# Two units evicted at once, one more tile scaled by ScalarE, and the diagonal and the gathers placed elsewhere in a graph network kernel

### What does this kernel compute?

```python
h = relu(layernorm(x))
# layer 0: two hypergraph convolutions, each  D_inv * A @ (B_inv * A^T @ (h @ W)) + b, relu between
x = x + L0(h, [src, dst])
h = relu(layernorm(x))
# layer 1, per edge: e = silu(silu([h[src], h[dst], weight] @ eW1 + eb1) @ eW2 + eb2)
agg = segment_sum(e, src)
x = x + silu([h, agg] @ nW1 + nb1) @ nW2 + nb2
```

### Which lines change?

ScalarE now evicts the units 1 and 2, 3 and 4, ... with one instruction each, from a PSUM tile of two banks into two neighbouring places of `RB`, which is one tensor now (unit 49 goes alone); its row sums are of the pair. `sums` runs five units behind `counts` rather than three. ScalarE scales three tiles of a group and VectorE two (`AT`). GpSimd makes the diagonal's operands after group 2 of its turn, not after group 7. In the edge network each of the six gathers of a pair waits for its own sixth of the pair before, where all six waited for the end of the pair before that.

```diff
@@ -21,7 +21,7 @@
 TC = 70
 CAP = TC * P
 GT = 5
-AT = 2
+AT = 3
 TWO = 2.0 ** -9
 NGR = TC // GT
 KEYS = 102
@@ -487,7 +487,8 @@
         with tz:
             p1 = ExitStack()
             with p1:
-                RB = [sbt(p1, f"RB{n}", [P, PIECE, 512], fp8) for n in range(NSLOT)]
+                RBA = sbt(p1, "RB", [P, NSLOT * PIECE, 512], fp8)
+                RB = [RBA[:, n * PIECE:(n + 1) * PIECE, :] for n in range(NSLOT)]
                 RT = [sbt(p1, f"RT{n}", [P, 2 * PIECE, P], bf16) for n in range(NSLOT)]
                 gs = sbt(p1, "rows_of", [P, NU], fp32)
                 mg = sbt(p1, "mg", [P, NU], fp32)
@@ -545,7 +546,7 @@
                 R = [pst(p1, f"R1{n}") for n in range(2)]
                 S = pst(p1, "S1")
                 HP = pst(p1, "HP1")
-                PS = [pst(p1, f"PS{n}") for n in range(4)]
+                PS = [pst(p1, f"PS{n}", fp32, 1024) for n in range(2)]
                 c_init, v_key, v_oh, v_rk, v_lh, v_sb, v_ld = (sem(f"c_{n}") for n in ("init", "key", "oh", "rk", "lh", "sb", "ld"))
                 v_un, v_dg, v_ep, v_mx, v_gs, p_r, p_s, p_u, p_h = (sem(f"c_{n}") for n in ("un", "dg", "ep", "mx", "gs", "pr", "ps", "pu", "ph"))
                 a_c, a_u, a_h, d_ld = (sem(f"c_{n}") for n in ("ac", "au", "ah", "dld"))
@@ -570,7 +571,8 @@
 
                 def bank(u):
 
-                    return PS[(u + 2) % 4]
+                    k, y = divmod(u - 1, 2) if u else (1, 0)
+                    return PS[k % 2][:, y * 512:(y + 1) * 512]
 
                 def made(u):
 
@@ -578,7 +580,7 @@
 
                 def kept(i, u):
 
-                    return (i - 1) * NU + (u + 1) - (2 if u < 2 else 4)
+                    return (i - 1) * NU + (max(2 * ((u - 1) // 2) - 1, 0) if u else -1)
 
                 def slots_to(g, w):
 
@@ -689,7 +691,7 @@
                             payload(i, b)
                             for g in range(NGR):
                                 onehots(i, g)
-                                if behind and g == NGR // 2:
+                                if behind and g == 2:
                                     diagonal(i - 2)
 
                         turn(0, 0, False)
@@ -868,13 +870,16 @@
                         def step(i, u, before):
                             counts(i, u)
                             if u == 0 and before:
+                                sums(i - 2, 45)
+                                sums(i - 2, 46)
+                            if u == 1 and before:
                                 sums(i - 2, 47)
                                 sums(i - 2, 48)
-                            if u == 1 and before:
+                            if u == 2 and before:
                                 sums(i - 2, 49)
                                 selves(i - 2)
-                            if u >= 4:
-                                sums(i - 1, u - 3)
+                            if u >= 6:
+                                sums(i - 1, u - 5)
 
                         def turn(i, rank, unit, tail, before, mark=None):
                             for g in range(NGR):
@@ -909,7 +914,7 @@
                             turn(j * 2 + 2, True, True, True, True, mark)
                         turn(NCH, False, True, True, True)
                         turn(NCH + 1, False, False, True, True)
-                        for u in (47, 48, 49):
+                        for u in range(45, NU):
                             sums(NCH - 1, u)
                         selves(NCH - 1)
 
@@ -960,25 +965,32 @@
 
                         def keep(i, u):
                             c = i - 1
+                            if u % 2 and u < NU - 1:
+                                return
                             e.wait_ge(p_u, c * NU + (u + 1))
                             if u == 0:
                                 past(e, v_dg, c)
                                 e.activation(scc[:, :], bank(0)[:, 0:2], ACT.Copy, scale=TWO).then_inc(a_u, 1)
                                 return
-                            n, k = divmod(u - 1, PIECE)
-                            if u == 1:
-                                past(e, v_gs, c * 2)
-                            if u == NU // 2:
-                                e.wait_ge(v_gs, c * 2 + 1)
-                            if k == 0:
-                                past(e, d_st[n % NSLOT], uses(n, c) * 32)
-                                if n >= NSLOT:
-                                    e.wait_ge(p_h, c * NU + PIECE * (n - NSLOT + 1))
-                                else:
-                                    past(e, p_h, c * NU - NU + PIECE * (n + NSLOT + 1 if n < 3 else n + 1))
+                            first = u if u % 2 else u - 1
+                            for w in range(first, u + 1):
+                                n, k = divmod(w - 1, PIECE)
+                                if w == 1:
+                                    past(e, v_gs, c * 2)
+                                if w == NU // 2:
+                                    e.wait_ge(v_gs, c * 2 + 1)
+                                if k == 0:
+                                    past(e, d_st[n % NSLOT], uses(n, c) * 32)
+                                    if n >= NSLOT:
+                                        e.wait_ge(p_h, c * NU + PIECE * (n - NSLOT + 1))
+                                    else:
+                                        past(e, p_h, c * NU - NU + PIECE * (n + NSLOT + 1 if n < 3 else n + 1))
                             e.sem_inc(s_mark, 1)
-                            e.activation(RB[n % NSLOT][:, k, :].bitcast(u8).rearrange("p (n x) -> p n x", x=2),
-                                         bank(u)[:, :].rearrange("p (x n) -> p n x", x=2), ACT.Copy, accum_out=gs[:, u:u + 1]).then_inc(a_u, 1)
+                            n, k = divmod(first - 1, PIECE)
+                            at, y = (n % NSLOT) * PIECE + k, u + 1 - first
+                            e.activation(RBA[:, at:at + y, :].bitcast(u8).rearrange("p y (n x) -> p y n x", x=2),
+                                         PS[((u - 1) // 2) % 2][:, 0:y * 512].rearrange("p (y x n) -> p y n x", y=y, x=2),
+                                         ACT.Copy, accum_out=gs[:, u:u + 1]).then_inc(a_u, y)
 
                         def result(c):
                             e.wait_ge(p_h, c * NU + NU)
@@ -1021,6 +1033,7 @@
                     @block.vector
                     def _(e):
                         e.memset(mxr[:, :], 0.0).then_inc(v_mx, 1)
+                        e.memset(gs[:, :], 0.0)
                         e.memset(mg[:, :], 0.0).then_inc(v_gs, 1)
                         e.memset(E3[:, :, 3 * F:W3], 1.0)
 
@@ -2263,10 +2276,10 @@
                     with e.If(fits(e)):
                         e.wait_ge(l_k, 1)
                         for k in range(NPAIR):
-                            if k >= 2:
-                                e.wait_ge(l_p, (k - 1) * NGF + OFF)
                             for q in range(2):
                                 for t in range(NXT):
+                                    if k >= 1:
+                                        e.wait_ge(l_p, (k - 1) * NGF + (q * NXT + t) * GPP + OFF)
                                     e.indirect_dma_start(Qx[k % 2][0:XW[t], q, t, :], None, tab_q3,
                                                          bass.IndirectOffsetOnAxis(ap=tidx[0:XW[t], 2 * k + q, t:t + 1], axis=0)).then_inc(l_gq[k % 2], 16)
                         for p in range(2):
```

### Where does the old version spend its time?

How to read it: one execution, slowest core, us unless ns; L and a number is a source line. 1 busy time by engine, 2 the same in 40 slices (tenths; PEclk the granted TensorE clock), 3 DMA queues, 4 the chain that set the end, 5 groups by cost and what they waited for, 6 DMA issues and landing times. The chain is left out here.

```text
span 8354.5 us, 251689 instructions
## 1 busy us (share of the span) xinstructions
PE 7619.1 (91%) x80310; PEld 7130.3 (85%) x80310; DVE 7070.0 (85%) x15142; ACT 5292.0 (63%) x12950; POOL 3208.0 (38%) x4182
## 2 busy tenths in 40 slices
PE   2999999999999979999788899958999999999996
PEld 1888888888888879999788888858999999999994
DVE  7999999999999967775898888647999999999993
ACT  2899899899999840000677787625666666666662
POOL 4999999999999930000000000001111111111110
PEclk9999999999999989998899999858999999999998
DMA  2777777777777787774899999744333444344432
GB/s 68 161 173 172 169 174 173 173 170 169 175 170 174 169 194 190 190 190 122 197 222 223 216 241 240 171 117 134 117 113 116 115 117 113 117 114 116 116 115 70
DMA packets 1523000, 1309.63 MB, mean 157 GB/s; under 512 B 797344, under 2 KB 1337364, under 8 KB 1521212
## 3 DMA queue, kind: packets, MB, share of 16 engines
q1 hardware_dynamic: 1506126, 1269.86, 62.3%
q0 software_dynamic: 14112, 26.84, 1.5%
q10 hardware_dynamic: 1840, 0.53, 0.0%
HBM read 777.89 MB, written 361.62 MB: 136 GB/s over the span
## 5 line engine op out<-in xcount | busy, mean ns | idle before, releaser
L675 POOL TENSOR_SCALAR OH<-iot,kd 128x102 bf16<-128x102 bf16 x3440 | 2627.7, 782 | 0.0
L2270 POOL DMA_INDIRECT Qx<-tab_q,tidx x294 | 349.3, 1188 | 4667.3 <-DVE skt L2304 2598.7
L980 ACT ACTIVATE RB<-PS 128x512 uint8<-128x512 f32 x2401 | 1408.5, 599 | 88.7 <-PE PS L840 65.2
L1491 PE MATMUL wp<-AF,XS 128*128 128x256 f32 x9604 | 1205.0, 283 | 170.9 <-issue 118.1
L1491 PEld LDWEIGHTS wp<-AF,XS 128*128 128x128 f32 x9604 | 1152.8, 191 | 206.0 <-issue 205.0
L856 PE MATMUL HP<-T3a,RB 128*128 128x193 bf16 x9604 | 1199.7, 248 | 76.3 <-ACT RB L980 75.5
L1517 ACT ACTIVATE AF<-RG 128x1536 fp32r<-128x1536 uint8 x686 | 1022.6, 1491 | 344.6 <-PE wp L1491 209.2
L2291 ACT ACTIVATE Z<-Zb 128x512 f32<-128x512 f32 x882 | 556.0, 630 | 977.6 <-DVE Zb L2348 977.6
L856 PEld LDWEIGHTS HP<-T3a,RB 128*128 128x128 fp8e4 x9604 | 862.5, 97 | 152.2 <-issue 98.2
L1571 DVE CAST AF<-RG 128x2048 fp32r<-128x2048 uint8 x686 | 813.2, 1222 | 157.6 <-DMA RG<-adjT 66.0
L2241 PEld LDWEIGHTS p<-eW2s,Y 128*128 128x128 f32 x7056 | 923.3, 191 | 23.9
(11 more groups left out here) (340 smaller groups left out, 15055.5 us busy)
## 6 DMA issues: line engine op xcount, KB each, us to landing
RG<-adjT SPq DMA_DIRECT2D x1372, 224.0 KB, 6.9
sdb<-bk SPq DMA_DIRECT2D x245, 768.0 KB
adj<-RB SPq DMA_DIRECT2D x343, 448.0 KB, 2.9
adjT<-RT SPq DMA_DIRECT2D x686, 224.0 KB, 3.7
RG<-adj SPq DMA_DIRECT2D x686, 224.0 KB, 4.5
sdb<-bk SPq DMA_DIRECT2D x49, 384.0 KB
WR<-wk SPq DMA_DIRECT2D x882, 9.0 KB
tab_p<-Pst SPq DMA_DIRECT2D x25, 512.0 KB, 3.0
```

What stands on the lines that cost most here:

```text
L675: ins = e.tensor_scalar(OH[:, g * GT + k, :], iot1[:, 0:KEYS], kd[:, g * GT + k:g * GT + k + 1], None, ALU.is_equal)
L980: e.activation(RB[n % NSLOT][:, k, :].bitcast(u8).rearrange("p (n x) -> p n x", x=2), bank(u)[:, :].rearrange("p (x n) -> p n x", x=2), AC ...
L1491: ins = e.matmul(ps[b][:, 0:256], lhsT=XS[:, n * PB + m, :, :].rearrange("p c f -> p (c f)"), rhs=AF[:, (b + n) % 3, m, :], start=n == 0 a ...
```

### What were the times without the change?

| | |
|---|---|
| time, median of 3 | 8349.66 us (8336.22 to 8354.26) |
| profiled execution | 8356.46 us, span 8354.5 us |
| TensorE busy | 7619.1 us, 91% |
| VectorE busy | 7070.0 us, 85% |
| ScalarE busy | 5292.0 us, 63% |
| GpSimd busy | 3208.0 us, 38% |

### Did it help?

Change in run time: +3.4%.

The changed kernel takes 8640.32 us (median of 9, 8596.12 to 8656.9) against 8354.15 us for the kernel before in the same series: ratio 1.0338, 95% interval 1.032 to 1.0357, so 286 us slower. The forecast was 8325 us and faster.

The account below looks back on a forecast made before the run. GpSimd was taken to bound the building stage at 57 us a chunk, 49 chunks. From 8350 us, 20 came off for its relief and 5 for TensorE's waits, giving 8325 us, range 8270 to 8385.

Parts of the forecast that it names:

- rival: Building stage: ScalarE, 55.4 us work plus 2.8 us waits, becomes the limit at 58 us a chunk; 8400 us; slower 0.23.
- ScalarE's chunk at 55.4 us of work: Building stage: ScalarE's work grows from 51.7 to about 55.4 us a chunk, staying under GpSimd's 57.
- the bad case: Building stage: ScalarE's remaining waits, some 2.8 us a chunk, add to its work and make it the limit; 8400 us.
- The pair copy: Building stage, ScalarE: a pair costs 1.04 us for the 1.17 of two, -3.4 us a chunk over 24 pairs.
- The distance of the sums: Sums five units behind take small waits off TensorE; no more than 5 us, together with the spread gathers.
- GpSimd's relief: Building stage: VectorE's lighter scaling disturbs GpSimd less, estimated 0.4 us a chunk, or 20 us in all.
- The diagonal: Building stage: ScalarE's 2.5 us wait a chunk for GpSimd's diagonal goes; costs nothing today, but gives room for added work.
- The gathers: Last stage: spreading them takes small waits off TensorE; no more than 5 us, together with the sums five behind.

### Why was the prediction wrong?

The forecast was 8325 us with the loss at most a rival; measured were 8640 us, 286 more than before. Nearly all of the loss lies in the building stage: its end, the last copy out of `HP`, came at 3299 us and not at 3037, 262 us later, and one of its 49 chunks took 63.7 us and not 58.2.

- **The main cause is the third tile on ScalarE, on top of an order in which ScalarE and TensorE wait for each other.** With the third tile given back to VectorE and the gathers as before, and all else of the change kept, the kernel took 8447.8 us and building ended at 3125 us and not at 3299: 173.5 of the 262 us lost there. Alone, in the kernel before, the third tile cost 98.1 us (8453.5 us in all), with ScalarE busy for 97% of the stage. Diagonal, sums and pairs without it cost 88.4 us. The sum is 186.5; the other 75 of the 262 us arise only when both are there.
- **ScalarE's work was summed rightly, its waits were not: this is the step that failed.** The prediction put ScalarE's chunk at 55.4 us of work, under GpSimd's 57, and concluded that GpSimd goes on setting the pace; its waits were put at 2.8 us even in the bad case. ScalarE's work came out at 55.2 us, but it stood idle for 8.5 us beside it, and 55.2 + 8.5 = 63.7 is the chunk that was measured. An engine that works in order needs its work and its waits to fit, and the change made the waits longer.
- **Why they grew.** The bucket matmuls need ScalarE's scaled tiles, now six scalings long, and units of a pair that stand behind those matmuls make the pair's copy wait too, and with it the next group's work of ScalarE. In about half the groups the matmuls fall between the two units of a pair. TensorE waited 110.1 us for the scaled tiles from 1000 to 2400 us (2.5 us in the kernel before), and ScalarE 73.9 us for pairs, half of it at split pairs and half at pairs wholly behind the matmuls. Moving only TensorE's order, so that no pair is split by the bucket matmuls, took building from 3299 to 3190 us; with two tiles the same move gave 24 us. With whole pairs the third tile cost 88 us, like alone (98); with split pairs 173.5. That interplay is shown. Not shown is which wait weighs most: up to 30 of the 109 us may come from a pause of TensorE at the head of its loop (below), which shrank with the same move.
- **The pair copy does not pay.** It was counted as 3.4 us a chunk off ScalarE's work (1.17 less 1.04, 24 times, is 3.1), and took off 3.3 (52.4 to 49.1). But ScalarE's idle time rose from 6.6 to 10.9 us a chunk, and with two tiles, the sums five behind and the early diagonal in both, building ended 51 us later with pairs than with single units. In the changed kernel TensorE waited once in each chunk for a bank of a pair (38.8 us in 22 times, with no such wait before).
- **The distance of the sums was taken as a small gain and is a loss.** With single units, two tiles and the early diagonal, sums five units behind ended building at 3075 us against 3027 with the diagonal alone. TensorE pauses for some 3.7 us (78.2 us in 21 times) at the head of its loop in every second chunk. That the pause makes up these 48 us is likely and not shown; TensorE also waits there for a tile of VectorE, `SBd`, 42 times and 44.9 us in all, which it did not do before.
- **GpSimd's relief came and had no use.** The claim was that GpSimd never rests, so a less busy VectorE speeds up the kernel, by 20 us. With the third tile alone a one-hot took 1211.5 / 1622 = 0.747 us and not 0.770, which is 1.6 us a chunk where 0.4 were counted. But GpSimd was no longer the limit, and waited for loads that SyncE issues behind ScalarE's copies. The Trainium skill, page "SBUF — State Buffer", section "Who interferes with whom", has VectorE instructions with two SBUF inputs contend with GpSimd ones that read SBUF; the trace agrees in direction, and a lower pace of VectorE is in that number too.
- **The diagonal: right that its wait was nearly free.** Moving it (with the gathers) gave 8345.3 us, ratio 0.9976; the 2.5 us wait of each chunk was worth 10 us in all.
- **The gathers: right that they matter little.** Spreading them, with the diagonal moved, left the edge network at 2500.6 us (2501.0 before). The 21 us that it lost in the changed kernel are for 14 us the place of its loop, told below; 7 are open.
- **The rival had the right engine and too small a size.** The prediction's way to the other side said that ScalarE, with 55.4 us of work and 2.8 of waits, becomes the limit at 58 us a chunk, and 8400 us; it counted from a chunk of 57 us, but the marks put the kernel before at 58.2 already, so by its own sum nothing would have been lost. The chunk came to 63.7 us, since the waits were 8.5.

### What carries over to other kernels?

Where four engines are all over 90% busy, as in the building stage here, the spare time of one that works in order is not room for work: add up its work and the waits it will have in the new order, and ask of every merged step whether its second half lies behind something that the same engine must deliver. Try a batched copy together with an order of the producer that never splits a batch. After an edit compare the stages that were not touched: if one has moved, look at its granted clock and at where its loop lies in the instruction stream before blaming the edit.

### What did the runs show of the hardware that was not expected?

- **A loop's place in TensorE's instruction stream costs time.** The edge network's code was the same in all these kernels (but for GpSimd's gathers). With its loop starting at instruction 8309 it took 2501.0, 2500.6, 2501.5 and, with sums and pairs altered but the start restored, 2501.5, 2505.8 and 2507.7 us; at 8264 it took 2512.0 to 2521.9, at 8220 2580.1. Idle increments ahead of the loops, and nothing else, took 74 us off the last (the whole kernel went from 8483.7 to 8384.7 us). Up to 20 of these 74 us may be the clock: TensorE was at the lower of its two levels for 46.6 us of that stretch without the increments and for 6.8 with them. In what way the place costs time is not shown, and why it is 2501.5 in one and 2507.7 in another is open.
- **A pause at the head of the building loop, mostly with no releaser,** 3.4 to 3.9 us on average at every second chunk, in every kernel with the sums five behind and in none of the three without; with whole pairs and three tiles it was shorter, 39.2 us in 19 times. In the changed kernel the profile does name a releaser, GpSimd's one-hots, for 13 of the 20 stops of the matmuls, but the stops were as long without one. Restoring the loop's start did not remove it. Its end and its length (1345 or 1302 instructions, not 1391) still differed, and they were not tried. The Trainium skill, "Runtime: NRT & Kernel Launch", section "Instruction fetch mechanics", says that a taken branch to a target outside the fetched window has to fetch the target before it goes on. The pause lies where the loop starts anew, which agrees; no run here shows the window or the fetch itself.
